# Attention over image columns: fc weight moved onto v, f16 halves in the attention product, and the residual added by an accumulating transfer

## The diff under test

Wfc is applied to v before the attention product: fv = v times Wfc by an f32 product, and u = fv times the transposed probabilities is already the last convolution's result, so f and its halves are gone. u takes f16 halves, three passes of each product: fv_hi, fv_lo and pT_hi, pT_lo are made by ScalarE (high) and VectorE (low, out of PSUM). v is now laid out like q and k (channels on partitions). VectorE no longer casts k or normalises x from SBUF to SBUF; it takes over k's and v's relu and the relu of the result, while ScalarE takes xn, k_hi and the high halves. Both scalings of the probabilities are on GpSimd. relu's result is written over x in SBUF, and x is added to it again from DRAM by an accumulating transfer that GpSimd issues, one chunk (an eighth of a sample) a step; a chunk is stored when that has landed. q's and k's halves have two buffers, and statistics are taken in 18 steps from the seventh on.

The diff is cut to the steps; what it removes stands in the kernel above, and only added and kept lines are shown.

SyncE: a chunk is stored once x has been added to it, and the next sample's chunk follows it.

```diff
+                    for c in range(CHUNKS):
+                        sp.wait_ge(x_added[c], (s + 1) * 16)
+                        store(s, buf, c)
+                        load(s + 2, buf, c)
```

TensorE, the whole step:

```diff
+            def qkv_passes(m, n):
+                return [(wT_hi[:, m, :], x_hi[n][:, :, :]), (wT_lo[:, m, :], x_hi[n][:, :, :]),
+                        (wT_hi[:, m, :], x_lo[n][:, :, :])]
             def step(i, par):
...
                 nxt = 1 - par
...
+                if live(i - 1):
+                    wait(pe, pT_lo_done, i - 1)
+                    for w in range(PAIR):
+                        wait(pe, probs_done[w], i)
+                        for a in range(HALVES):
+                            for b in range(HALVES):
+                                last = nc.tensor.transpose(t_ps[:, w, b, a * 128:(a + 1) * 128],
+                                                           probs[nxt][w][:, a, b * 128:(b + 1) * 128], ident[:, :])
+                    last.then_inc(t_in_psum, 1)
+                if live(i):
+                    wait(pe, q_lo_done, i + 1)
                     wait(pe, k_lo_done, i + 1)
...
                     for w in range(PAIR):
                         wait(pe, exp_done[w], i)
                         for a in range(HALVES):
                             rows = slice(a * 128, (a + 1) * 128)
                             last = product(s_ps[w][:, a * H:(a + 1) * H],
...
+                                           [(q_hi[par][:, rows, w], k_hi[par][:, :, w]),
+                                            (q_hi[par][:, rows, w], k_lo[par][:, :, w]),
+                                            (q_lo[par][:, rows, w], k_hi[par][:, :, w])])
                         last.then_inc(s_in_psum[w], 1)
+                if live(i + 2):
+                    wait(pe, x_lo_done, i + 3)
+                    if not live(i):
+                        wait(pe, v32_done, i + 2)
+                    wait(pe, fv_lo_done, i + 1)
+                    product(v_hw, qkv_passes(2, par)).then_inc(v_in_psum, 1)
+                    wait(pe, q32_done, i + 2)
+                    product(q_hw, qkv_passes(0, par)).then_inc(q_in_psum, 1)
+                    wait(pe, k32_done, i + 2)
+                    product(k_hw, qkv_passes(1, par)).then_inc(k_in_psum, 1)
                 if live(i + 1):
...
+                    wait(pe, v32_done, min(i + 3, N) if isinstance(i, int) else i + 3)
+                    if not live(i + 2):
+                        wait(pe, fv_lo_done, i + 1)
+                    for t in range(PAIR * HALVES):
+                        w, tok = t // HALVES, slice(t % HALVES * 128, (t % HALVES + 1) * 128)
+                        last = nc.tensor.matmul(vf_ps[:, t * C:(t + 1) * C], v32[nxt][:, tok, w], wT[:, 3, :],
+                                                start=True, stop=True)
+                    last.then_inc(fv_in_psum, 1)
                 if live(i - 1):
...
+                    wait(pe, fv_lo_done, i)
+                    wait(pe, y_done, i - 1)
+                    wait(pe, pT_lo_done, i)
                     for w in range(PAIR):
...
+                        last = product(u_ps[:, w * H:(w + 1) * H],
+                                       [(values[nxt][:, w * HALVES + b, :], pT[:, w, b, :]) for b in range(HALVES)
+                                        for values, pT in ((fv_hi, pT_hi), (fv_lo, pT_hi), (fv_hi, pT_lo))])
+                    last.then_inc(u_in_psum, 1)
```

ScalarE, the whole step:

```diff
+            def step(i, par, buf, p, s):
                 nxt = 1 - par
+                if live(i):
+                    wait(act, fv_in_psum, i + 1)
+                    wait(act, u_in_psum, i - 1)
+                    nc.scalar.activation(fv_hi[par][:, :, :].rearrange("p t c -> p (t c)"), vf_ps[:, :],
+                                         ACT.Copy).then_inc(fv_hi_done, 1)
                 if live(i - 1):
...
+                    wait(act, u_in_psum, i - 1)
+                    wait(act, t_in_psum, i)
+                    nc.scalar.activation(pT_hi[:, :, :, :].rearrange("p w b h -> p (w b h)"),
+                                         t_ps[:, :, :, :].rearrange("p w b h -> p (w b h)"),
+                                         ACT.Copy).then_inc(pT_hi_done, 1)
+                if live(i + LEAD):
+                    ahead = isinstance(p, int) and p + LEAD >= PAIRS
+                    col = (p + LEAD - PAIRS if ahead else p + LEAD) * PAIR
+                    xb = 1 - buf if ahead else buf
+                    if isinstance(p, int) and p + LEAD in (0, PAIRS):
+                        wait(act, shift_done, s + 2 if ahead else 1)
+                    wait(act, x_lo_done, i + 2)
+                    nc.scalar.activation(xn[nxt][:, :, :], Xhw[xb][:, :, bass.ds(col, PAIR)], ACT.Identity,
+                                         bias=shift[xb][:, :], scale=rstd[xb][:, :]).then_inc(xn_done, 1)
+                if live(i):
+                    for w in range(PAIR):
+                        wait(act, max_done[w], i + 1)
+                        wait(act, t_in_psum, i - 1)
+                        wait(act, rsum_done[w], i)
+                        for a in range(HALVES):
+                            last = nc.scalar.activation(probs[par][w][:, a, :], s_ps[w][:, a * H:(a + 1) * H], ACT.Exp,
+                                                        bias=negmax[w][:, a:a + 1], accum_out=sums[w][:, a:a + 1])
+                        last.then_inc(exp_done[w], 1)
+                if live(i + 3):
+                    wait(act, xn_done, i + 4)
+                    wait(act, k_in_psum, i + 2)
+                    nc.scalar.activation(x_hi[nxt][:, :, :], xn[nxt][:, :, :], ACT.Copy).then_inc(x_hi_done, 1)
                 if live(i + 2):
...
+                    wait(act, q_in_psum, i + 3)
+                    wait(act, q_lo_done, i + 2)
                     nc.scalar.activation(q32[:, :, :], q_hw, ACT.Relu, bias=bq_scaled[:, :],
                                          scale=SCALE).then_inc(q32_done, 1)
...
+                    wait(act, q32_done, i + 3)
+                    wait(act, s_in_psum[1], i + 1)
+                    nc.scalar.activation(q_hi[par][:, :, :], q32[:, :, :], ACT.Copy).then_inc(q_hi_done, 1)
+                    wait(act, k32_done, i + 3)
+                    nc.scalar.activation(k_hi[par][:, :, :], k32[:, :, :], ACT.Copy).then_inc(k_hi_done, 1)
```

```diff
+            def add_x(s, buf, c):
+                nc.gpsimd.dma_start(X[buf][:, c * CHUNK:(c + 1) * CHUNK], x_dram[s, :, c * CHUNK:(c + 1) * CHUNK],
+                                    accum_op=ALU.add).then_inc(x_added[c], 16)
+            def step(i, par, buf, p, s):
                 nxt = 1 - par
...
+                if isinstance(p, int) and p == 28 and not (isinstance(s, int) and s == B - 1):
+                    normaliser(s + 1, 1 - buf)
+                if live(i + 1):
+                    wait(pool, q_hi_done, i + 2)
+                    nc.gpsimd.tensor_tensor(q_lo[nxt][:, :, :], q32[:, :, :], q_hi[nxt][:, :, :],
+                                            ALU.subtract).then_inc(q_lo_done, 1)
+                    wait(pool, k_hi_done, i + 2)
+                    nc.gpsimd.tensor_tensor(k_lo[nxt][:, :, :], k32[:, :, :], k_hi[nxt][:, :, :],
+                                            ALU.subtract).then_inc(k_lo_done, 1)
+                if live(i):
+                    for w in range(PAIR):
+                        wait(pool, rsum_done[w], i + 1)
+                        nc.gpsimd.tensor_tensor(
+                            probs[par][w][:, :, :], probs[par][w][:, :, :],
+                            rsum[w][:, :].rearrange("p (a o) -> p a o", o=1).to_broadcast([128, HALVES, H]),
+                            ALU.mult).then_inc(probs_done[w], 1)
+                if live(i + 3):
+                    wait(pool, x_hi_done, i + 4)
+                    nc.gpsimd.tensor_tensor(x_lo[nxt][:, :, :], xn[nxt][:, :, :], x_hi[nxt][:, :, :],
                                             ALU.subtract).then_inc(x_lo_done, 1)
...
+                if isinstance(p, int) and 2 <= p < 2 + CHUNKS and not (isinstance(s, int) and s == 0):
+                    if p == 2:
+                        pool.wait_ge(y_done, s * PAIRS)
+                        pool.sem_inc(sample_done, 1)
+                    add_x(s - 1, 1 - buf, p - 2)
...
+            pool.wait_ge(y_done, N)
+            pool.sem_inc(sample_done, 1)
+            for c in range(CHUNKS):
+                pool.wait_ge(stored[c], (B - 1) * 16)
+                add_x(B - 1, (B - 1) % 2, c)
```

```diff
+            def reciprocal_sum(i, w):
+                wait(dve, exp_done[w], i + 1)
+                wait(dve, probs_done[w], i)
+                nc.vector.reciprocal(rsum[w][:, :], sums[w][:, :]).then_inc(rsum_done[w], 1)
+            def step(i, par, buf, p, s, measured=(), loads=None, statistic=None):
+                if live(i - 2):
+                    behind = isinstance(p, int) and p < 2
```

(202 more changed lines are left out.)

168 lines of the change are left out of this document (28 added, 140 removed).

## The computation

```python
q, k, v = (relu(conv1x1(gn(x), W, b)) for W, b in ((wq, bq), (wk, bk), (wv, bv)))
attn = softmax(einsum('bwhc,bwgc->bwhg', q, k) / sqrt(C), axis=-1)
o = einsum('bwhg,bwgc->bwhc', attn, v)
out = x + relu(conv1x1(o, wfc, bfc))
```

## The kernel as it stood

| what | value |
|---|---|
| median of 3 runs | 3484.9 us |
| profiled execution / its span | 3481.28 us / 3479.5 us |
| granted TensorE clock, mean over the span | 0.996 |
| busy: PE / DVE / ACT / POOL | 98% / 94% / 88% / 66% |
| chain that ended last: PE / DVE | 89% / 7% |
| mean per step: DVE / ACT / POOL busy (busy divided by 512) | 6.37 / 6.01 / 4.46 us |
| a transfer of x in, issue to landing | 7.3 us |
| a transfer of the result out | 9.4 us |
| last 24 us (3455 to 3479) | PE busy 0.82 us, 350 GB/s moved |

### One profiled run, no edit

How to read it: one execution, slowest core, us unless ns; L and a number is a source line. 1 busy time by engine, 2 the same in 40 slices (tenths; PEclk the granted TensorE clock), 3 DMA queues, 4 the chain that set the end, 5 groups by cost and what they waited for, 6 DMA issues and landing times.

```text
span 3479.5 us, 75733 instructions
## 1 busy us (share of the span) xinstructions
PE 3400.3 (98%) x25094; PEld 2584.7 (74%) x25094; DVE 3259.7 (94%) x6904; ACT 3076.8 (88%) x7682; POOL 2286.0 (66%) x2070
## 2 busy tenths in 40 slices
PE   5999999999999999999999999999999999999996
PEld 3777777777777777777777777777777777777775
DVE  7999999999999999989999999999999999999885
ACT  4999999899998999989999899998999989999996
POOL 3666666666666666666666666666666666666664
PEclk9999999999999999999999999999999999999998
DMA  4004040040400404013040210403004040040202
GB/s 196 0 0 193 0 178 15 0 193 0 193 0 31 162 0 193 0 70 123 0 193 0 113 81 0 193 0 155 39 0 193 0 193 0 23 170 0 97 0 97
DMA packets 38090, 269.33 MB, mean 77 GB/s; under 512 B 4737, under 2 KB 5250, under 8 KB 5250
## 3 DMA queue, kind: packets, MB, share of 16 engines
q1 hardware_dynamic: 38018, 268.72, 19.5%
HBM read 134.48 MB, written 134.22 MB: 77 GB/s over the span
## 4 chain that ended last, share of the span: by engine, by line
PE 89%; DVE 7%; issue 1%; ACT 1%; POOL 0%; SPq 0%; DMA 0%; DVEq 0%; POOLq 0%; ACTq 0%
PE o_ps L203 24%; PE s_ps L203 19%; PE vf_ps L203 18%; PE t_ps L246 11%; PE q_ps L203 9%; PE k_ps L203 8%; DVE negmax_w L448 1%; DVE o_lo L452 1%; DVE x_sample L487 1%; DVE probsT_w L467 1%; DVE probs_w L429 1%; DVE pieces L373 1%; DVE v L437 0%; ACT q L305 0%; ACT k L308 0%
## 5 line engine op out<-in xcount | busy, mean ns | idle before, releaser
L340 POOL TENSOR_TENSOR probs_w<-probs_w,rsum_w 128x512 f32<-128x512 f32 x512 | 533.1, 1041 | 715.0 <-DVE rsum_w L443 715.0
L203 PE MATMUL o_ps<-probsT_w,v 128*128 128x256 f32 x4096 | 977.6, 381 | 0.5 <-ACT probsT_w L311 0.5
L284 ACT ACTIVATE probs_w<-s_ps,negmax_w 128x256 f32<-128x256 f32 x2048 | 947.6, 493 | 0.0
L203 PEld LDWEIGHTS o_ps<-probsT_w,v 128*128 128x128 f32 x4096 | 735.5, 189 | 206.2 <-ACT probsT_w L311 117.1
L350 POOL TENSOR_TENSOR k_lo<-k,k_hi 128x512 f16<-128x512 f32 x512 | 593.4, 1159 | 414.4 <-DVE k_hi L464 414.4
L448 DVE TENSOR_REDUCE negmax_w<-s_ps 128x2 f32<-128x512 f32 x1024 | 673.3, 679 | 4.0 <-PE s_ps L203 4.0
L305 ACT ACTIVATE q<-q_ps,bq_scaled 128x512 f32<-128x512 f32 x512 | 352.4, 688 | 322.1 <-PE q_ps L203 322.1
L346 POOL TENSOR_TENSOR x_lo<-xn,x_hi 128x512 f16<-128x512 f32 x512 | 596.7, 1166 | 1.6 <-ACT x_hi L296 1.6
L352 POOL TENSOR_TENSOR q_lo<-q,q_hi 128x512 f16<-128x512 f32 x512 | 597.4, 1167 | 0.0
L203 PE MATMUL s_ps<-k_hi,q_hi 128*128 128x256 f16 x2048 | 563.2, 275 | 6.0 <-POOL q_lo L352 5.9
L246 PEld LDWEIGHTS t_ps<-ident,probs_w 128*128 128x128 f32 x4096 | 478.8, 141 | 113.6 <-POOL probs_w L340 13.6
(11 more groups left out here) (67 smaller groups left out, 6856.2 us busy)
## 6 DMA issues: line engine op xcount, KB each, us to landing
x_sample<-in_x SPq DMA_DIRECT2D x128, 1024.0 KB, 7.3
out_x<-x_sample SPq DMA_DIRECT2D x128, 1024.0 KB, 9.4
w_raw<-in_L_conv_wq SPq DMA_DIRECT2D x1, 64.0 KB
w_raw<-in_L_conv_wk SPq DMA_DIRECT2D x1, 64.0 KB
w_raw<-in_L_conv_wv SPq DMA_DIRECT2D x1, 64.0 KB
w_raw<-in_L_conv_wfc SPq DMA_DIRECT2D x1, 64.0 KB
b_raw<-in_L_conv_bq SPq DMA_DIRECT2D x1, 0.5 KB
b_raw<-in_L_conv_bk SPq DMA_DIRECT2D x1, 0.5 KB
```

Of the source, the lines that this page charges most:

```text
L203: last = nc.tensor.matmul(psum, stationary, moving, start=(n == 0), stop=(n == len(pairs) - 1))
L284: last = nc.scalar.activation(probs[par][w][:, a, :], s_ps[w][:, a * H:(a + 1) * H], ACT.Exp, bias=negmax[w][:, a:a + 1], accum_out=sums[w ...
L340: nc.gpsimd.tensor_tensor(probs[nxt][1][:, :, :], probs[nxt][1][:, :, :], rsum[1][:, :].rearrange("p (a o) -> p a o", o=1).to_broadcast([1 ...
```

## Expected

TensorE was taken to bound the kernel, with VectorE becoming as tight and the pT_lo chain at about 6.5 us a step. Steps 3330, start 40, sample changes 30, end 50 and loads 20 gave 3470 us, range 3370 to 3600.

## Timing with the edit

Change in run time: +1.6%.

The kernel after the change took 3537.71 us (median of 4 runs, 3535.2 to 3539.46) against 3484.1 us before: ratio 1.0155, 95% interval [1.0135, 1.0175]. It is 1.55% slower. The runs before include one of 3755.28 us in a slower state of the chip; the ratio is taken from the fast runs alone. The profiled execution's span went from 3479.5 to 3535.2 us, 55.7 us more.

The account below looks back on a forecast made before the run.

Parts of the forecast that it names:

- TensorE's step: TensorE's work in one step after the change: transposes, scores, v, q and k, u and fv, 6.41 us, 0.17 less.
- the chain through pT_lo: In each step u waits for pT_lo, behind maximum, exponential and reciprocal of the same step's scores: about 6.5 us.
- The strongest way to the other side: The pT_lo chain, or VectorE in statistics steps, sets 6.9 us a step: about 3650 us; slower by over 2%: 0.30.
- 512 steps: All steps of the kernel after the change, together about 3330 us, against 3369 before.
- start (40): The time at the kernel's start, 40 us, taken to stay as before.
- sample changes (30): The changes from one sample to the next, about 30 us, taken to stay as before.
- the end (50): At the kernel's end the added transfer stands before the last store: 24 us become about 50.
- waiting loads (20): The next sample's loads wait for adding and storing, a chunk at a time: perhaps 20 us in all.

## Review

### Why the prediction was wrong

The prediction was 3470 us, within 2%, with 3370 to 3600 as range; the kernel took 3537.71 us. It lies in the range and within 2%, but on the other side of the time before. That the range holds it is owed to its width: every term of the sum that was wrong erred to the same side.

**The main cause is the adding transfer of the last sample, which stands bare at the end.** A chunk holds some rows of every column, so no chunk of the last sample is complete before the last step, and then 8.4 MB must be added from DRAM before they can be stored. From the last relu to the end it was 21.9 us before and 63.6 after, 41.7 of the 55.7 us of the two profiled spans; the queues were 97% busy there and held 41.0 us by adding, 20.6 by storing. With the last sample's eight adding transfers left out the kernel took 3492.88 us and its end 21.9 us again.

The whole difference is three parts, each measured. With no adding transfers at all the kernel took 3464.02 us, and the last relu came 17.4 us earlier than before the change: that is what the rest of the change won, not split further. With them it came 31.4 us later than that, since VectorE waits for the next sample's chunks: with the statistics merely taken from the tenth step on, and all transfers in place, 31.1 us of it were back (3506.01 us). The end took 41.7 us more. -17.4 + 31.4 + 41.7 = 55.7.

**What was right.** TensorE's step was counted at 6.41 us, and with the wait for pT_lo moved behind the first four passes of u it measured 6.42. The parts were close: u 1.31 where 1.36 was forecast, fv 0.93 where 0.87 was. Of VectorE's operations, assumed at 0.68 us each, the maxima and fv_lo took 0.69 and those with relu 0.73 to 0.75. That the chain through pT_lo would bind, at about 6.5, was foreseen; it gave 6.56. The strongest way to the other side, 6.9 us a step by that chain or by VectorE in the statistics steps, did not come: steps with two pieces of statistics took 6.56 like the others, and 6.42 once the wait was moved.

**What failed is the sum**: 512 steps (3330 us), start (40), sample changes (30), the end (50) and waiting loads (20). It was off by its base, and three of its terms were mis-sized.

- The base. The same terms for the kernel before (512 steps of 6.58, 40 for the start, 30 for sample changes, 24 at the end) give 3463 us, and that kernel had taken 3485. The 22 us not found there came off the forecast without a reason. As a difference, the terms of the prediction gave -39 + 26 + 20 = +7 us, slower, while their total read as faster. The sign was lost here.
- The steps. 512 steps at about 6.50 us against 6.58 were to win 39 us. The step was 6.56, since u started 0.15 us after pT_lo's end and TensorE stood 0.14 us a step. A plain step won 0.02 us, 10 us over 512; all that the change won ahead of the end was 17.4, because the steps in which the next sample's statistics are taken had been longer before (6.61 us on average, and 6.56 in the kernel without adding transfers).
- The end. "24 us become about 50" gives adding what a plain store costs. It was 41.7 us more, not 26.
- The loads behind adding and storing: "perhaps 20 us in all" was 31.4. They also wait because a store beside adding transfers took twice its time (17 to 18 us, not 8 to 9).

Base 22, steps 21.6, end 15.7 and loads 11.4 make 70.7 us: the way from the forecast, 15 us faster than before, to the 55.7 us slower that the spans show.

### What to carry to other kernels

A transfer that takes work off a busy engine cost the steps beside it nothing here (a plain step took 6.56 us with and without): look at the end of the program, where the last block's added transfer stands bare, and at each load that queues behind it. Forecast a change as a difference of terms, and first make the same terms add up to the measured time of the kernel before. Where a product is a sum of passes on high and low halves, let the passes on what is ready first go first; here the wait on the last half, moved by four passes, was worth about 44 us.

### What the runs showed of the hardware

Adding in a transfer cost twice the time of a plain transfer. In the stretch from 3455 to 3536 us of the changed kernel, by queue (packets, MB, share of 16 engines):

```profile
q0 software_dynamic: 1152, 8.39, 50.6%
q1 hardware_dynamic: 1152, 8.39, 25.4%
```

The same 8.39 MB in the same number of packets held the queues 0.506 x 81 = 41.0 us when added and 0.254 x 81 = 20.6 us when stored. The stretch moved 264 GB/s from the last relu on, with the queues 97% busy, where the kernel without the last adding transfers stored at 396 to 439 GB/s. The Trainium skill, "DMA: Bandwidth & Descriptors", section "Anatomy of one DMA — SWDGE (gpsimd) path", fits a transfer that GpSimd issues as 2.0 us plus its bytes at 436 GB/s, which for 8.39 MB taken as one transfer is an estimate of 21 us. The plain stores, though SyncE issued them and in eight parts, come near that, with 21.9 us; the adding transfers, which GpSimd issued, held the queues 41.0 us and do not.

A wait cost TensorE more than its length. With the wait for pT_lo moved, TensorE stood idle 2.70 us for a load at 320.87; in the stretch from 321.6 to 325.1 its clock was granted at 0.51, the lower of its two levels, and passes of 512 columns started 0.43 us apart in place of 0.215. That happened at 11 of 14 sample changes there, and at none in the kernel with later statistics, which waits for no load.

GpSimd's operations next to an issue were longer: k_lo took 1.45 us at 1814.62, in a step in which a transfer was issued, and 1.17 us at 1828.99, in one without. It did not reach the time: in the kernel with later statistics, which issues as many transfers, the steps with an issue took 6.56 us like the others (by the starts of fv_lo).
